# Graph network layer: the slot sums are added to the dense fields in two halves, each with its own semaphore

### What does this kernel compute?

```python
# attention, for each of 8 heads; row = src, col = dst of an edge
scores = einsum('ehd,ehd->eh', q[row], k[col]) * scale + bias
m = segment_max(scores, row)
p = exp(scores - m[row])
alpha = p / segment_sum(p, row)[row]
out = segment_sum(alpha[:, :, None] * v[col], row)
...
# graph layer, for each of 2 edge types
agg = segment_sum(where(edge_type == 0, msgs[0], msgs[1]), row)
out = agg + x @ root + bias
```

### Which lines change?

The 128 x 320 add of a slot becomes two adds of 128 x 160, the first over fields 0 to 4 and the second over fields 5 to 9. The first halves count on a new semaphore, `low_added`, and the second halves on `slot_added`. Each half waits only for the same half of the slot before. What TensorE waits for is unchanged.

```diff
-        slot_mm, slot_added = sem("slot_mm"), sem("slot_added")
+        slot_mm, low_added, slot_added = sem("slot_mm"), sem("low_added"), sem("slot_added")
...
                 for k in range(BATCH):
                     s = b * BATCH + k
                     dve.wait_ge(slot_mm, s + 1)
-                    if s >= 1:
-                        dve.wait_ge(slot_added, s)
-                    to = rows_of[:, :, bass.ds(offsets[b % 2 * BATCH + k], BIN)]
                     got = ps[:, s % SLOT_BANKS, 0:SLOT_W].rearrange("p (a r) -> p a r", r=BIN)
-                    dve.tensor_tensor(to, got, to, ALU.add).then_inc(slot_added, 1)
+                    for half, added in enumerate((low_added, slot_added)):
+                        own = slice(half * NM // 2, (half + 1) * NM // 2)
+                        to = rows_of[:, own, bass.ds(offsets[b % 2 * BATCH + k], BIN)]
+                        if s >= 1:
+                            dve.wait_ge(added, s)
+                        dve.tensor_tensor(to, got[:, own], to, ALU.add).then_inc(added, 1)
+            dve.wait_ge(low_added, NS)
             dve.wait_ge(slot_added, NS)
```

### What does the profiler show before the change?

One profiled execution on the slowest core, in us unless ns is written; L12 is line 12 of the kernel. 1 busy time (PEld: TensorE's weight loads), 2 busy tenths in 40 slices (PEclk: granted clock), 3 DMA queues, 4 the chain that ended last, 5 costly groups with the idle time before them and its releaser, 6 DMA issues.

```text
span 662.2 us, 6216 instructions
## 1 busy us (share of the span) xinstructions
PE 574.6 (87%) x1975; PEld 251.2 (38%) x1975; DVE 310.4 (47%) x571; ACT 193.1 (29%) x427; POOL 267.7 (40%) x221
## 2 busy tenths in 40 slices
PE   4657989884655999999997999986999999999996
PEld 1112322221100544444443555435864444444442
DVE  8983771006400566667666777759012400340023
ACT  0223211000002966666632534315220111011210
POOL 9577777777561998878850001120000000000000
PEclk9868999997688899999997999997999999999999
DMA  8994999997999300000003031462000000000001
GB/s 319 408 415 184 392 408 394 412 391 275 406 408 401 120 0 2 0 0 1 0 0 128 0 128 54 138 176 79 0 1 0 0 1 0 0 1 0 0 17 48
DMA packets 25583, 94.48 MB, mean 143 GB/s; under 512 B 4176, under 2 KB 6608, under 8 KB 18768
## 3 DMA queue, kind: packets, MB, share of 16 engines
q1 hardware_dynamic: 20880, 89.63, 35.0%
q0 software_dynamic: 4384, 4.43, 1.9%
q10 hardware_dynamic: 288, 0.03, 0.0%
HBM read 84.41 MB, written 9.67 MB: 142 GB/s over the span
## 4 chain that ended last, share of the span: by engine, by line
PE 71%; DMA 8%; DVE 8%; another core or an unknown queue 7%; ACT 3%; issue 2%; SPq 0%; POOL 0%; DVEq 0%; ACTq 0%
PE ps L892 31%; PE ps L1003 20%; PE ps L914 5%; PE ps L1069 4%; PE ps L1016 4%; DMA ring<-left 4%; DMA ring<-whole 4%; PE ps L1037 3%; PE ps L1025 2%; PE ps L887 2%; DVE dense L750 1%; DVE dense L633 1%; ACT dense L481 1%; DVE dense L779 1%
## 5 line engine op out<-in xcount | busy, mean ns | idle before, releaser
L436 POOL DMA_INDIRECT edge_rows<-pool_mem x128 | 124.2, 971 | 49.7 <-issue 43.9
L1003 PE MATMUL ps<-ring,pool_mem 128*128 128x320 f32 x384 | 134.1, 479 | 5.7 <-ACT pool_mem L546 3.8
L779 DVE TENSOR_TENSOR dense<-ps,dense 128x320 f32 x192 | 94.5, 492 | 87.7 <-PE ps L1003 80.3
L280 POOL TENSOR_TENSOR ring<-pool_mem 128x1280 f32<-128x1280 f32 x48 | 111.7, 2336 | 34.4 <-PE ps L1003 18.6
L914 PE MATMUL ps<-ring,wrows 128*32 128x512 f32 x576 | 93.8, 701 | 32.6 <-DMA ring<-whole 25.8
L1003 PEld LDWEIGHTS ps<-ring,pool_mem 128*128 128x128 f32 x384 | 59.4, 190 | 81.6 <-DVE dense L779 52.8
L892 PE MATMUL ps<-dense,qk 128*128 128x512 f32 x192 | 83.1, 592 | 0.0
L537 ACT ACTIVATE ring<-iota_f,pool_mem 128x128 f32<-128x128 f32 x192 | 61.2, 390 | 1.6
L892 PE MATMUL ps<-pool_mem,dense 128*128 128x512 f32 x128 | 55.8, 594 | 1.6 <-ACT pool_mem L607 1.6
L914 PEld LDWEIGHTS ps<-ring,wrows 128*32 128x32 f32 x576 | 18.6, 118 | 95.7 <-issue 41.8
L892 PEld LDWEIGHTS ps<-dense,qk 128*128 128x128 f32 x192 | 36.2, 190 | 44.0 <-issue 44.0
(11 more groups left out here) (138 smaller groups left out, 490.2 us busy)
## 6 DMA issues: line engine op xcount, KB each, us to landing
ring<-whole SPq DMA_DIRECT2D x48, 1024.0 KB
ring<-left SPq DMA_DIRECT2D x16, 768.0 KB
w_rows<-wrows SPq DMA_DIRECT2D x16, 256.0 KB
dense<-w_rows SPq DMA_DIRECT2D x16, 256.0 KB
edge_rows<-dense POOLq DMA_DIRECT2D x2, 1296.0 KB, 10.6
pool_mem<-edge_rows SPq DMA_DIRECT2D x1, 2160.0 KB, 11.4
edge_rows<-pool_mem POOLq DMA_INDIRECT x128
ring<-w SPq DMA_DIRECT2D x1, 2048.0 KB, 7.5
```

Of the source, the lines that this page charges most:

```text
L280: eng.tensor_tensor(batch_of(rhs, b).rearrange("p s (a r) -> p s a r", r=BIN), edges[:, own, 1:1 + NM].unsqueeze(3).to_broadcast([P, BATCH ...
L436: pool.indirect_dma_start(out=edge_rows, out_offset=bass.IndirectOffsetOnAxis(ap=edge_idx[:, j:j + 1], axis=0), in_=fields[:, j, :], in_of ...
L779: dve.tensor_tensor(to, got, to, ALU.add).then_inc(slot_added, 1)
L1003: mm(ps[:, s % SLOT_BANKS, 0:SLOT_W], targets[:, turn, :], rhs[:, turn, :], start=True, stop=True).then_inc(slot_mm, 1)
```

### How fast was the old version?

| what | us |
|---|---|
| time, median of 3 runs | 665.52 |
| lowest and highest | 664.25, 668.55 |
| time of the profiled execution | 663.98 |
| span of the profiled execution | 662.2 |
| VectorE busy over the span | 310.4 |
| TensorE busy over the span | 574.6 |
| GpSimd busy over the span | 267.7 |
| VectorE's 192 slot adds (L779), busy | 94.5 |
| idle time of VectorE just before them | 87.7 |

### Faster or slower?

Change in run time: -3.4%.

| | before | after |
|---|---|---|
| time, median | 664.9 us (4 runs, 664.25 to 668.55) | 641.85 us (4 runs, 640.43 to 644.26) |
| span of the profiled execution | 662.2 us | 639.7 us |
| slot stage, first add's start to last add's end | 137.8 us | 116.8 us |

The ratio is 0.966, 95% interval 0.961 to 0.972: the kernel became 3.4% faster. So 21.0 of the 22.5 us between the two spans arise in the slot stage. Another 1.3 us lie ahead of it, where the kernels do the same work (first add at 215.9 against 217.2 us), and behind it nothing changed: 307.2 us before, 307.0 after.

A forecast was written before the change was run, and what follows sets the result against it. VectorE was taken to limit the slot stage at 0.719 us a slot; after the change three coupled engines would settle at 0.607. 191 times the difference is 21 us, and 665.5 minus 21 gives 644 us, 8 in 10 between 636 and 661.

The forecast's parts named there:

- VectorE alone limits the stage at 0.69 us a slot, 0.49 of work and 0.20 of gap: Slot stage before the change: VectorE's adds start 0.69 us apart, 0.49 us work plus 0.20 us from end to start.
- A half takes 0.335 us: VectorE's split add: 160 elements for each partition take about 0.335 us, at 0.98 ns an element.
- Each half's own chain asks 0.335 plus 0.20, 0.535 us a slot, and this is more than the occupancy: VectorE in the slot stage: same-half waits ask 0.535 us a slot; two halves occupy the engine about 0.51 us.
- The offset loads and stalls add 0.03 us a slot, VectorE then needs 0.565: VectorE in the slot stage: 0.03 us of loads on top of the half chain's 0.535, giving 0.565 us a slot.
- Three engines of nearly the same pace, coupled by banks and turns, settle at 0.607 us: Slot stage after the change: VectorE 0.565, GpSimd 0.584, TensorE 0.54 us, coupled by six banks and four turns: about 0.607.
- the sum of 21 us: Slot stage's forecast saving: 191 times (0.719 minus 0.607) us, all on the path.
- The way to the other side, address arithmetic paid in every gap, 738 us: Rival on VectorE's adds: every instruction pays the 0.20 us gap, about 738 us; slower by over 1% had chance 0.09.

### Why the prediction came out

The forecast was 644 us with a range of 636 to 661; 641.85 us was measured. The main cause is the one forecast: before the change, each of the 192 adds waited for a semaphore that the add just before it released at its end (a fresh wait), and started 0.20 us after that end, with VectorE idle meanwhile. With two halves on two semaphores, the other half's work covers this gap. The idle time of VectorE in the slot stage fell from 43.3 to 13.9 us, its busy time grew from 94.5 to 103.0 us, and the stage went from 137.8 to 116.8 us. Three runs show it. With the same halves, each waiting for the half just before it, the kernel took 724.6 us. With the same halves, the low one waiting for the whole slot before, it took 676.3 us, more than the 663.4 us of the kernel before on that chip. And with undivided adds that alternate between two separate targets, so that none waits for the one before it, it took 632.1 us: no split, and still the gain, for it was the wait and not the size of the instruction. What the forecast had too simple is the gap itself. It took the 0.20 us for the travel of the semaphore, and the address arithmetic for a rival of that; in the trace of the kernel before, 0.04 us pass until the wait is over, and 0.16 us are the wait instruction, the address arithmetic (0.05 us) and the steps between them in VectorE's queue, none of which starts before the wait is over.

Term by term:

- *VectorE alone limits the stage at 0.69 us a slot, 0.49 of work and 0.20 of gap.* Right. With undivided adds in two alternating chains, the same in number and elements but with no fresh wait, the stage took 108.2 us.
- *A half takes 0.335 us.* 0.320 us measured. Two halves were forecast to occupy the engine 0.51 us; with the low half waiting for the whole slot before, the high half started 0.24 us behind the low one, which makes 0.48.
- *Each half's own chain asks 0.335 plus 0.20, 0.535 us a slot, and this is more than the occupancy.* Right for the low halves. 16 halves take 4.28 us, 0.535 us a slot. In the trace after the change 154 of 191 low halves start 0.207 or 0.208 us after the end of the low half before, the same gap as where every wait is fresh. The high halves are held by the low half of their own slot: they start 0.24 us after it, every time, and 0.215 to 0.220 us after the high half before in most slots, where 0.14 would be enough by the fresh wait alone.
- *The offset loads and stalls add 0.03 us a slot, VectorE then needs 0.565.* This term was mis-sized, by 0.026 us a slot or 5 us in all. The load of eight values is one queue instruction of 0.597 us and, in the traces, starts about when the last add ahead of it starts. Behind a whole add it showed as 0.14 us beyond the usual gap (0.34 against 0.20 of idle); behind short halves that run without gaps it shows as 0.45 us every eight slots, 0.056 a slot. The period became 4.73 us, 0.591 us a slot.
- *Three engines of nearly the same pace, coupled by banks and turns, settle at 0.607 us.* The pace was right and the reason wrong. The pace over the stage is 0.609 us (332.4 less 215.9 less 0.24 from a low half to its high half, by 191), but GpSimd has next to no part in it: with 44 of its 48 groups left out the kernel took 641.1 us against 641.85, the period of eight slots still 4.73 us. TensorE could do 0.568 us a slot, as it did with undivided adds in two chains, and was estimated at 0.54. The forecast gave 0.042 us a slot to coupling. The measured 0.044 above 0.565 are 0.026 more for the loads and 0.018 for the start of the stage and a few stalls: the first eight slots took 6.84 us in place of 4.73, at a lower granted clock of TensorE, and that is 2.1 of these 3.4 us. Two errors met, which is luck; the sum of 21 us is the measured 21.0, but not by this step's reasoning.
- *The way to the other side, address arithmetic paid in every gap, 738 us.* Refuted in that form: with undivided adds in two chains there were as many address instructions as before, and the gaps vanished. Where a wait is fresh it is paid as part of the gap: with halves that each wait for the half just before, the kernel took 724.6 us, not far from the 738.

The Trainium skill, "VectorE: DVE Perf Modes", section "The DRAIN you can't avoid", says that chained VectorE operations gain nothing from leaving semaphores out, and its section "Rules for kernel authors" advises fewer operations, not fewer semaphores. By that rule the change, with 192 more operations, would have lost time. Here the measurement decides otherwise: 0.20 us for each fresh wait, and more operations in less time. The rule does hold for the split by itself, which cost 13 us while the low half still waited for the whole slot before.

### What carries over to other kernels?

Where each of an engine's operations waits for the one before, look at the idle time before each, not only at its length: here a gap of the same size before every one was the price of the fresh wait, and a second independent chain on the same engine covered it. Whether a split into two chains pays depends on what the second instruction adds: here 0.15 us of recorded work a slot, against a gap of 0.20 us, and the pace went from 0.69 to 0.53 us a slot. It paid only with the second semaphore; split without it, the kernel lost 13 us. If the order of the data can be arranged so that neighbours never meet the same target, keep the operations whole: that made the stage another 8.6 us shorter here (108.2 against 116.8), as a bound from a kernel whose sums land in the wrong places.

### What did the runs show of the hardware?

- Two adds on VectorE, the second waiting for the first: 0.20 to 0.21 us from recorded end to start with two waits and the address arithmetic ahead of it, 0.14 with one wait less. Of 0.20 us, 0.04 pass before the queue goes on, 0.02 are the wait instruction, 0.05 the address arithmetic, and the rest lies between them and ahead of the add. Without a fresh wait the second starts 0.08 us before the recorded end of the first (0.24 after its start, at a length of 0.32).
- A register load on VectorE's queue takes 0.342 us for four values and 0.597 for eight, by an estimate from these two alone some 0.064 us a value (0.255 by 4) and 0.087 fixed. In the Trainium skill, "DMA: Bandwidth & Descriptors", section "Latency and other measured facts", about 600 ns stand as the floor of such a load. The load of eight agrees with that number; the load of four lies well under it, so the measurement decides.
- How much of such a load is seen depends on what runs meanwhile: the same 0.597 us showed as 0.14 us beside whole adds and as 0.45 us beside halves.
